# Second quantised matmul with the weights as the stationary operand, interleaved with the first masked-attention block; value projections moved ahead of the input scale

### What does this kernel compute?

```python
x = x + xattn(layernorm(x), ctx)                    # softmax attention on ctx, one head
x = x + quant_ffn(layernorm(x), w1, b1, w2, b2)     # the change acts here
x = x + masked_attention(layernorm(x), ctx, mask)   # 16 heads of 16
x = x + float_ffn(layernorm(x), ...)                # 8-bit float hidden values

def quant_linear(x, w, b):
    s_in = max(max(x), EPS) / 255                   # one number, over all tokens
    xq = clip(round(x / s_in), 0, 255) * s_in
    s_w = max(max(abs(w), axis=1), EPS) / 127       # one per output feature
    wq = clip(round(w / s_w), -128, 127) * s_w
    bq = round(b / (s_in * s_w)) * (s_in * s_w)
    return xq @ wq.T + bq

def quant_ffn(x, w1, b1, w2, b2):                   # hidden size 1024
    return quant_linear(relu(quant_linear(x, w1, b1)), w2, b2)
```

### Which lines change?

The weights `w2qT` become the stationary operand of the second matmul and the hidden values stream in 512 columns, so that the output comes with features on partitions; bias and scale are then per partition, and eight transposes (`back`) bring each block to tokens again. The multiply writes an int16 copy `hqi` (ACT makes 25 of the 32 slices, DVE seven); one DVE operation per half block clamps it into bf16. DVE also adds the result to `x_sb`, in place of POOL. The order of block 0 of the masked attention is written out and mixed with the last blocks of the second matmul on PE, ACT and DVE. The projections of the second attention's values and its bias stand ahead of the spreading of the input's maximum; the broadcast of `sw2` by a diagonal matrix and its reciprocal go; the first half of the mask's conversion stands later; ACT clamps two of the four input blocks. The diff, cut:

```diff
...
-MD = 3
-PACT = 5
+DVE_INT = ((0, 1, 2), (0, 4), (0, 4), ())
...
+        hqi = [a.bitcast(I16).rearrange("p (m t) -> p m t", m=FC) for a in (r4[:], r2[:, 2048:4096])]
...
-            return 4 + 2 * i if blk else i
+            return 4 + 2 * i if blk else 2 + i
...
+        def out_banks(blk):
+
+            return 4 + DC * (blk % 2)
+
+        def converted(blk, half, by_dve):
+
+            return sum((m in DVE_INT[b]) == by_dve for b in range(blk + 1) for m in range(FC)
+                       if b < blk or m < FC // 2 * (half + 1))
...
+            pool.wait_ge(ln.mv, done(ln.mv, TPB * blk + TPB))
+            nc.gpsimd.tensor_tensor(nmean[:, sl], mv[:, :, 0], minus[:], ALU.mult).then_inc(ln.nmean, 1)
             pool.wait_ge(ln.var, blk + 1)
             nc.gpsimd.tensor_tensor(rstd[:, sl], ve[:, sl], mhalf[:], ALU.pow).then_inc(ln.rstd, 1)
-            nc.gpsimd.tensor_tensor(nmean[:, sl], mv[:, :, 0], minus[:], ALU.mult).then_inc(ln.nmean, 1)
...
+            pe.wait_ge(a_x1, done(a_x1, NT))
+            for b in range(B):
+                values_projection(b)
+            bias_projection()
             pe.wait_ge(kz_act, 2)
             pe.wait_ge(kz_dve, 2)
             spread_max(1, 3)
-            pe.wait_ge(w_diag, DC)
-            for c in range(DC):
-                last = mm(ps[:, 2, c * P:(c + 1) * P], ones_sb[:], diag2[:, c, :], start=True, stop=True)
-            last.then_inc(w_row, 1)
-
+            for b in range(B):
+                rest_values_projection(b)
 
             pe.wait_ge(w_ev, 1)
...
+                pe.wait_ge(b_xqa if blk // 2 else b_xq, blk % 2 + 1)
...
-            pe.wait_ge(a_x1, done(a_x1, NT))
-            for b in range(B):
-                values_projection(b)
-            for b in range(B):
-                rest_values_projection(b)
-            bias_projection()
             input_turn(0)
             input_turn(1)
-            pe.wait_ge(w_rowe, 1)
             first(0, range(4))
...
-            def second(blk, ms=range(FC)):
-                for m in ms:
-                    if m < PACT:
-                        pe.wait_ge(c_hqd, PACT * blk + m + 1)
-                    else:
-                        pe.wait_ge(c_hqa, (FC - PACT) * blk + m - PACT + 1)
-                    for j in range(TPB):
-                        if m == 0:
-                            pe.wait_ge(c_mul, done(c_mul, TPB * blk + j + 1 - TPB))
-                        mm(bank(4 + j, D), hq[:, bass.ds(blk % 2, 1), m, j * P:(j + 1) * P], w2qT[:, m, :],
-                           start=(m == 0), stop=False, skip_group_check=True)
-                if FC - 1 not in ms:
-                    return
-                pe.wait_ge(s_row_ok, 1)
+            def second(blk, half):
+
+                if half == 0 and blk > 1:
+                    pe.wait_ge(c_x2, blk - 1)
+                pe.wait_ge(c_hq, done(c_hq, 2 * blk + half + 1))
+                for m in range(FC // 2 * half, FC // 2 * (half + 1)):
+                    for c in range(DC):
+                        last = mm(bank(out_banks(blk) + c, TB), w2qT[:, m, c * P:(c + 1) * P], hq[:, blk % 2, m, :],
+                                  start=(m == 0), stop=(m == FC - 1))
+                        if m == FC - 1:
+                            last.then_inc(c_mm, 1)
+
+            def back(blk):
+
+                pe.wait_ge(c_y, DC * (blk + 1))
                 for j in range(TPB):
-                    mm(bank(4 + j, D), ones_sb[0:1, :], bqrow[0:1, :], start=False, stop=True,
-                       skip_group_check=True).then_inc(c_mm, 1)
-
-            with pe.Fori(0, NBLK - 1) as blk:
-                second(blk)
-
+                    for c in range(DC):
+                        at = D * (j % 2) + P * c
+                        last = nc.tensor.transpose(ps[:, out_banks(blk) + j // 2, at:at + P], yT[:, blk % 2, c, j * P:(j + 1) * P], idf[:])
+                last.then_inc(c_back, 1)
...
+            second(0, 0)
+            second(0, 1)
+            back(0)
+            second(1, 0)
+            second(1, 1)
+            second(2, 0)
+            back(1)
+            turn(0, 0)
+            turn(1, 0)
+            second(2, 1)
             pe.wait_ge(wq_lo, DC)
-            turn(0, 0)
-            second(NBLK - 1, range(FC // 2))
-            turn(1, 0)
-            second(NBLK - 1, range(FC // 2, FC))
-            for g in range(NQ):
-                queries(g, 0)
-            for blk in range(NBLK):
+            queries(0, 0)
+            queries(1, 0)
+            back(2)
+            rest_scores(0, 0)
+            second(3, 0)
+            scores(0, 0, 0)
+            second(3, 1)
+            turn(0, 1)
+            scores(1, 0, 0)
+            back(3)
+            turn(1, 1)
+            scores(2, 0, 0)
+            queries(0, 1)
+            queries(1, 1)
+            scores(3, 0, 0)
+            values(0, 0)
+            rest_values(0)
+            for blk in range(1, NBLK):
                 attention(blk)
...
+                    quantised_input(2)
+                    quantised_input(3)
...
-            with act.Fori(0, NBLK) as blk:
-                for m in range(MD, FC):
-                    h = hid[:, m, bass.ds(TB * blk, TB)]
-                    nc.scalar.activation(h, h, ACT.Copy, bias=RN, scale=sc2[:, m:m + 1]).then_inc(c_rn, 1)
-                act.wait_ge(c_mm, done(c_mm, TPB * (blk - 1)))
-                for m in range(PACT, FC):
-                    act.wait_ge(c_rn, (FC - MD) * blk + m - MD + 1)
-                    nc.scalar.activation(hq[:, bass.ds(blk % 2, 1), m, :], hid[:, m, bass.ds(TB * blk, TB)], ACT.Relu,
-                                         bias=rn_c[:]).then_inc(c_hqa, 1)
+            for blk in range(NBLK):
+                for m in range(FC):
+                    if m % (FC // 2) == 0:
+                        act.wait_ge(c_hq, done(c_hq, 2 * (blk - 2) + 2 * m // FC + 1))
+                    if m not in DVE_INT[blk]:
+                        nc.scalar.activation(hqi[blk % 2][:, m, :], hid[:, m, TB * blk:TB * (blk + 1)], ACT.Copy,
+                                             scale=sc2[:, m:m + 1]).then_inc(c_rn, 1)
...
+            exp(0, 0)
+            exp(1, 0)
+            apply(0, 1)
+            apply(1, 1)
+            exp(2, 0)
+            exp(3, 0)
+            xn_hi(0, 1)
+            apply(2, 1)
+            apply(3, 1)
+            exp(4, 0)
+            exp(5, 0)
+            xn_hi(1, 1)
+            exp(6, 0)
+            exp(7, 0)
+            query_copy(0, 1)
+            query_copy(1, 1)
+            exp(8, 0)
+            exp(9, 0)
+            group_copy(0, 0)
+            for blk in range(1, NBLK):
...
-            with pool.Fori(0, NBLK) as blk:
-                pool.wait_ge(c_mul, done(c_mul, TPB * blk + TPB))
-                nc.gpsimd.tensor_tensor(x_sb[:, tiles(blk, 0, TPB), :], x_sb[:, tiles(blk, 0, TPB), :], ymul[:],
-                                        ALU.add).then_inc(c_x2, 1)
+            for blk in range(NBLK):
                 norm_rstd(pool, LN[2], blk)
...
-            dve.wait_ge(d_mask, 16 * (1 + HG))
-            masks(0)
...
-            for c in range(DC):
-                nc.vector.tensor_scalar(diag2[:, c, :], idf[:], sw2[:, c:c + 1], None, ALU.mult).then_inc(w_diag, 1)
...
-            quantised_input(2)
-            quantised_input(3)
+            dve.wait_ge(d_mask, 16 * (1 + HG))
+            masks(0)
             masks(1)
 
-            dve.wait_ge(w_rowe, 1)
-            link(nc.vector.reciprocal(bqrow[:], sw2row[:]))
-            link(nc.vector.tensor_tensor(bqrow[:], b2row[:], bqrow[:], ALU.mult))
+            link(nc.vector.tensor_tensor(bqc[:], b2c[:], rw2[:], ALU.mult))
...
-            def quantised(blk):
-                for m in range(MD):
-                    h = hid[:, m, bass.ds(TB * blk, TB)]
-                    nc.vector.tensor_scalar(h, h, sc2[:, m:m + 1], RN, ALU.mult, ALU.add).then_inc(c_rnd, 1)
-                dve.wait_ge(c_mm, done(c_mm, TPB * (blk - 1)))
-                for m in range(PACT):
-                    if m < MD:
-                        dve.wait_ge(c_rnd, MD * blk + m + 1)
-                    else:
-                        dve.wait_ge(c_rn, (FC - MD) * blk + m - MD + 1)
-                    nc.vector.tensor_scalar(hq[:, bass.ds(blk % 2, 1), m, :], hid[:, m, bass.ds(TB * blk, TB)], -RN, 0.0,
-                                            ALU.add, ALU.max).then_inc(c_hqd, 1)
+            def hidden_int(blk, m):
+                if blk > 1:
+                    dve.wait_ge(c_hq, done(c_hq, 2 * (blk - 2) + 2 * m // FC + 1))
+                nc.vector.tensor_scalar(hqi[blk % 2][:, m, :], hid[:, m, TB * blk:TB * (blk + 1)], sc2[:, m:m + 1], None,
+                                        ALU.mult).then_inc(c_rnd, 1)
+
+            def quantised(blk, half):
+                dve.wait_ge(c_rnd, converted(blk, half, True))
+                dve.wait_ge(c_rn, converted(blk, half, False))
```

(78 more changed lines are left out.)

### What does the profiler show before the change?

The page is one execution under the profiler, slowest core; times in us unless marked ns, Lnnn a source line. Parts: engine busy times, 40 slices in busy tenths (PEclk is TensorE's granted clock), DMA queues, the critical chain, the costliest instruction groups (busy, mean ns, idle before and its releaser), DMA issues.

```text
span 307.6 us, 5377 instructions
## 1 busy us (share of the span) xinstructions
PE 264.8 (86%) x1718; PEld 165.7 (54%) x1720; DVE 198.1 (64%) x460; ACT 171.9 (56%) x312; POOL 57.5 (19%) x99
## 2 busy tenths in 40 slices
PE   4869999586883989965899999999888999999993
PEld 2446765362331656732435635635336767778883
DVE  0749887987998899716659878778973141313134
ACT  1287776554223994147468778776673377543430
POOL 2431976700000033530004002001010010000000
PEclk9999999959997897986599999999999999999999
DMA  7999540000000000000000000000000000010103
GB/s 220 353 336 239 143 154 2 2 0 0 2 0 1 3 0 0 0 2 0 0 2 0 0 3 2 1 2 0 0 2 0 0 2 0 3 68 0 69 0 139
DMA packets 11700, 13.47 MB, mean 44 GB/s; under 512 B 2485, under 2 KB 10677, under 8 KB 11445
## 3 DMA queue, kind: packets, MB, share of 16 engines
q1 hardware_dynamic: 11676, 13.18, 14.1%
HBM read 11.08 MB, written 2.10 MB: 43 GB/s over the span
## 4 chain that ended last, share of the span: by engine, by line
PE 55%; DVE 12%; issue 7%; ACT 6%; POOL 1%; DVEq 0%; ACTq 0%; POOLq 0%
PE ps L792 14%; PE ps L640 5%; PE ps L618 5%; PE ps L597 5%; DVE big L1283 5%; PE ps L802 4%; PE ps L670 4%; ACT big L969 3%; PE ps L706 2%; PE ps L682 2%; PE ps L630 2%; PE ps L553 2%; PE ps L603 1%; PE ps L653 1%; ACT stage L339 1%
## 5 line engine op out<-in xcount | busy, mean ns | idle before, releaser
L1349 DVE SCALAR_TENSOR_TENSOR big<-big,mask 128x1024 f32<-128x1024 f32 x40 | 48.7, 1241 | 18.1 <-ACT big L969 18.0
L969 ACT ACTIVATE big<-ps,shift_c 128x1024 f32<-128x1024 f32 x40 | 43.8, 1115 | 14.0 <-PE ps L640 12.6
L330 POOL TENSOR_TENSOR rstd<-ve,mhalf 128x4 f32<-128x4 f32 (+1 forms) x16 | 16.3, 1020 | 140.6 <-DVE ve L324 140.6
L1042 ACT ACTIVATE big<-ps,b1e 128x512 fp8e4<-128x512 f32 x32 | 21.9, 686 | 29.3 <-PE ps L792 29.3
L792 PE MATMUL ps<-big_r,w1eh 128*128 128x512 f32 x128 | 36.1, 403 | 1.5 <-DVE big_r L1427 1.5
L792 PEld LDWEIGHTS ps<-big_r,w1eh 128*128 128x128 f32 x128 | 23.3, 188 | 6.6 <-issue 1.7
L640 PE MATMUL ps<-r,kz 32*128 32x512 f32 x128 | 20.4, 711 | 6.7 <-ACT big L969 6.7
L597 PE MATMUL ps<-w2qT,r 128*128 128x256 bf16 x128 | 21.0, 314 | 4.1 <-DVE r L1312 2.7
L315 DVE BATCH_NORM_STATS2 st<-x_sb 128x6 f32<-128x256 f32 (+1 forms) x48 | 17.9, 414 | 5.9 <-DMA x_sb<-x 5.9
L1283 DVE TENSOR_SCALAR_CACHE_REDUCE big<-ps,b1i 128x1024 f32<-128x1024 f32 x16 | 19.6, 1282 | 3.0 <-PE ps L553 3.0
L1427 DVE TENSOR_TENSOR big_r<-ps,big_r 128x256 fp32r<-128x256 f32 (+1 forms) x16 | 6.1, 421 | 22.8 <-ACT big_r L1036 22.8
(11 more groups left out here) (175 smaller groups left out, 493.1 us busy)
## 6 DMA issues: line engine op xcount, KB each, us to landing
x_sb<-x SPq DMA_DIRECT2D x4, 512.0 KB, 7.0
big<-w SPq DMA_DIRECT2D x2, 1024.0 KB, 9.8
out<-r SPq DMA_DIRECT2D x4, 512.0 KB, 2.9
big<-maskT SPq DMA_DIRECT2D x1, 1024.0 KB
big<-w_1T SPq DMA_DIRECT2D x1, 1024.0 KB, 16.3
w1e_sb<-w_1T SPq DMA_DIRECT2D x1, 1024.0 KB, 5.5
big<-maskT SPq DMA_DIRECT2D x4, 208.0 KB
wq_sb<-wq1T SPq DMA_DIRECT2D x1, 512.0 KB
```

The lines of the kernel that those rows point to most:

```text
L969: nc.scalar.activation(es[:, u], ps[:, 2 * (u % 2):2 * (u % 2) + 2, :], ACT.Exp, scale=HD ** -0.5, bias=shift_c[:]).then_inc(t_exp, 1)
L1042: nc.scalar.activation(h8[:, blk % 2, m, :], ps[:, 2 + m % 4, :], ACT.Relu, bias=b1e[:, m:m + 1], saturate=False).then_inc(f_h8, 1)
L1349: nc.vector.scalar_tensor_tensor(out=es[:, u], in0=es[:, u], scalar=CAP, in1=mask[:, 1 if u < 2 else 0, TB * blk:TB * (blk + 1)].unsqueeze ...
```

### What were the times without the change?

| | before |
|---|---|
| runs | 310.27 us median of 3 (310.09 to 312.66) |
| the profiled execution | 309.37 us, span 307.6 us |
| PE busy | 264.8 us (86%) |
| DVE busy | 198.1 us (64%) |
| ACT busy | 171.9 us (56%) |
| POOL busy | 57.5 us (19%) |
| chain that ended last | PE 55%, DVE 12%, issue 7%, ACT 6% |
| granted TensorE clock, mean | 0.945 |

### What happened to the run time?

The kernel now needs 7.5% less time.

The kernel after takes 287.57 us (median of 4, 285.58 to 288.24) against 310.18 us before on the same chip: a ratio of 0.9252, 95% interval 0.9192 to 0.9312. (Ratios here leave disturbed executions out and medians do not, so the two can differ by some tenths of a per cent.)

A forecast was written before the change was run, and what follows sets the result against it. Order, not any engine, was taken to bound the stretch from hidden scale to attention block 1; overlap saves 12 to 13 us, and 1.5 us comes further ahead. 310.3 less 14 gives 296.5 us, between 290 and 304 us.

The forecast's parts named there:

- the forecast's mechanism: Hidden scale to attention block 1, 62.7 us: order, not any engine, bounds it; overlapping the two parts saves 12 to 13 us.
- a way to lose time in the new kernel: TensorE's clock falls to its lower level in gaps while slow clamps hold PE; part of the 313 us case.
- the stage as DVE's sum plus a fixed allowance: Hidden scale to attention block 1: DVE's 44 us in one fixed order plus 6 us of stalls gives 50 us.
- the eight operations that clamp int16 values into bf16: DVE's eight clamps of 2048 int16 elements in the stage, put at 1.22 us each, 10 us.
- DVE's other work: In the stage: ten mask operations of 1.22 us, and 22 us for conversions, scaling, additions, statistics and low parts.
- the stalls: DVE's waits in the stage, where ACT and PE feed it in turn: 6 us allowed.
- the transposes and POOL's addition: Second matmul: POOL's addition leaves the path and eight transposes per block replace the bias rows; no size given.
- Ahead of the stage: Before the hidden scale: 3.58 us of value projections move into PE's idle time, maximum's spreading starts later; 1.5 us counted.
- The mask conversion: On DVE, it moves in ahead of the first hidden maximum; counted within the 1.5 us ahead of the stage.
- The later blocks: Attention blocks after block 0: claimed unchanged.
- The slower case: Int16 clamps at half rate add 10 us to DVE and the clock falls: stage 66 us, kernel 313 us; slower 0.07.

### Why the forecast of 296.5 us had the direction and not the size

**The main cause.** The kernel is faster because block 0 of the masked attention runs while the last blocks of the second matmul are still being quantised. With block 0 alone put back into serial order the kernel took 299.85 us, and the stage from the hidden scale to the scores of block 1, which the change had cut from 62.5 to 44.0 us, was 57.3 us: 13.3 of the 18.5 us came back. Of these 13.3 us, 9.0 us are work that runs side by side and 4.3 us are TensorE's clock; the other 5.2 us, which stayed won, go with the new form of the quantising and the matmul and the addition on DVE. For block 0 this was the forecast's mechanism: that order bound the kernel there, and not an engine.

**What the forecast did not count: the clock.** Of the 13.3 us, 4.3 us are not work done side by side. In serial order PE idled 1.2 to 2.2 us between score groups, the granted clock fell from 1.00 to 0.50, and a group took 2.09 us in place of 1.14. With 48 useless matmuls in those gaps the serial order took 293.92 us, the stage 53.0 us, and the clock stayed at 1.00 in block 0. The Trainium skill (TensorE: Matmul & The Clock Gate, What's actually happening) says that TensorE's default state is throttled and that activity releases it; these two traces agree, with 0.50 beside the gaps and 1.00 with the gaps filled. The 4.3 us hold for the profiled execution of the serial order, of 300.67 us; its executions ranged from 296.83 to 302.13 us, the fastest at the highest mean clock, 0.963 against 0.933. The kernel before, with the same useless matmuls, took 303.32 us in place of 309.71 in the same session. The forecast saw TensorE's clock only as a way to lose time in the new kernel, and not as time that the old one was losing.

**The step that failed: the stage as DVE's sum plus a fixed allowance.** The forecast took 44 us of DVE work and 6 us of stalls, 50 us. Measured are 38.4 us busy and 5.6 us idle, 44.0 us. The term that was most mis-sized is the eight operations that clamp int16 values into bf16: 10 us had been put for them, at the 1.22 us of an int32 mask conversion of as many elements, and they took 0.69 us each, 5.5 us. The Trainium skill (Perfetto Trace Analysis, Engine Utilization) gives VectorE twice the rate for 16-bit types, INT16 among them, 491.52 G elements a second; by that page 128 x 2048 elements are an estimated 0.53 us; the measured 0.69 us lies 0.16 us above that, and far below 1.22 us. But the price alone does not carry the miss. With each clamp done twice, about the price that the forecast had put, the stage grew by 1.6 us only, to 45.6 us, and the kernel took 288.30 us: DVE was busy 42.9 us and idle 2.7. So of the 6.0 us by which the stage was forecast too long, the clamps account for 1.6 us; the rest is DVE's other work, put 1.1 us too high, and the stalls, 2.7 us where 6 had been allowed. Stalls are not a constant to be added. Early in the stage ACT's conversions set the pace (11.31 us busy of 11.57), and added work on DVE fell into its waits; in the last 22 us DVE was busy 20.5, and 1.5 us of added work there made the stage 1.5 us longer.

**The quantising and the matmul themselves** made the stage 5.2 us shorter even in serial order. The forecast took this part to be bound by order too, and named the transposes and POOL's addition without a price. But before, PE was busy 29.2 of the 32.9 us up to the first queries, and DVE 28.5; in the changed kernel with block 0 in serial order it was 20.2 and 22.0 of 25.7 us, with the last block's transposes, scaling and addition still to come there. The runs do not part this further. Two pieces can be read off the profile of before (timeline):

```profile
97.15 1.28 DVE L1305 TENSOR_SCALAR big<-big,sc 128x512 f32<-128x512 f32 x3
...
106.98 3.38 DVE L1305 TENSOR_SCALAR big<-big,sc  x3
107.26 2.42 POOL L1123 TENSOR_TENSOR x_sb<-x_sb,r 128x1024 f32 x1 [45.10 <-DVE r L1320]
...
111.69 1.99 PE L603 MATMUL ps<-bqrow,ones_sb 1*128 1x256 f32 x8
```

Three multiplies on DVE take 1.28 us alone and 3.38 us while POOL adds to `x_sb`, in two of the four blocks. The change took that addition from POOL; its multiplies take 0.48 us each. The Trainium skill (SBUF — State Buffer, SBUF: two separate sides) says that DVE and GpSimd share a pair of SBUF ports under an exclusive lock; the 3.38 us agree with it. The eight one-row matmuls that added the bias took PE 1.99 us in each block, 8.0 us in all; the eight transposes in their place take 1.09 us in each block. What either alone was worth was not tried.

**Ahead of the stage** 1.5 us had been forecast and 3.4 us came. The projections, 3.58 us on the chain before, ran in 1.95 us at their new place, in time that PE had idled (busy 0.00 us from 58 to 60 us before): the same eight matmuls met a granted clock of 0.50 at the old place (64 to 68 us) and of 1.00 at the new (58 to 60 us). With the projections put back alone, the hidden scale came 2.4 us later. The other 1.0 us stays open, as profiles of kernels whose programs are the same up to that scale differ there by 1 us. The mask conversion did move ahead of the first hidden maximum, as the forecast said, but cost nothing: it ended at 69.1 us, and that maximum waited for PE until 69.95 us.

**The later blocks** were forecast unchanged, and take 147.3 us in place of 148.3. All five profiles of kernels with the change show 147.1 to 147.3 us and both without it 148.3, so the 1.0 us goes with the change; why was not looked into. By the profiled spans the miss of 8.9 us (14 forecast, 22.9 measured) is 6.0 us in the stage, 1.9 ahead of it and 1.0 behind.

**The slower case** that the forecast named, clamps at half the rate it took and a falling clock, did not come: the clamps ran faster than taken, and the clock, 0.70 in the first 11.6 us of the stage, was at 1.00 from 105 us on.

### What carries over to other kernels?

Where two phases run one after the other and each leaves the engines partly idle, price their overlap by what each stretch waits for, not by the busiest engine's sum and a fixed allowance: an operation added or mis-priced on an engine that waits in that stretch costs a fraction of its length. Before forecasting, look at the granted clock in the stretch to be filled: where it is at the lower level, matmuls there cost nearly twice (2.09 us a score group in place of 1.14), and in both kernels tried here filling PE's gaps gave that back. A row for a price should have the same element type: the int16 clamp took 0.69 us where the int32 operation of as many elements took 1.22.

### What did the runs show of the hardware?

48 matmuls of 256 columns whose results nobody uses made the kernel before 2.1% faster (0.9789, 0.9698 to 0.9879): between its score groups TensorE had waited 1.2 to 2.2 us and fallen to its lower level; with the waits filled it stayed at the upper. Not all of the 6.4 us are shown to be the fillers' doing, as 0.9 us came ahead of the stage, and the queries ahead of the first filler ran faster too. In the changed kernel with block 0 in serial order, where the clock ahead of the fillers was 1.00 with and without them, the same matmuls brought 299.85 us down to 293.92.

The lower level also came where no gap of that size stands ahead of it. In the profile of before PE was busy throughout from 125 to 130 us, and the clock still fell in the next stretch; it had fallen from 115 to 120 us too, with one idle time of 1.07 us ahead:

```profile
115.00:120.00 5.00, 4.89 (x25) 3.16 (x25) 5.00 (x9) 3.96 (x8) 3.23 (x4) 0.67 0.00 0
...
125.00:130.00 5.00, 5.00 (x36) 4.05 (x34) 3.05 (x12) 0.58 (x1) 2.32 (x2) 1.00 0.00 0
130.00:135.00 5.00, 4.34 (x12) 3.07 (x11) 0.84 (x3) 1.31 (x2) 3.44 (x4) 0.66 0.00 0
```

With the gaps further on filled, the stretch from 130 to 135 us was at 1.00, but that from 115 to 120 us was at 0.66 again, ahead of any filler and with PE busy 5.00 us. A group of eight one-row bias matmuls had ended 0.5 to 3.1 us before each of these three falls, but behind the other five such groups in the two profiles the clock stayed at 1.00. The five profiles of kernels with the new matmul, which has no such groups, show no fall of this kind in the stage after 105 us. Nothing that was run explains this; it stays open.
